# Dense attention in a graph network: ScalarE computes the bent part of two heads, GpSimd one addition a tile, with 64-column sources and the next block's rows made ahead

**Trace summary.** One profiled execution on the slowest core, in us unless ns is written; L12 is line 12 of the kernel. 1 busy time (PEld: TensorE's weight loads), 2 busy tenths in 40 slices (PEclk: granted clock), 3 DMA queues, 4 the chain that ended last, 5 costly groups with the idle time before them and its releaser, 6 DMA issues.

```text
span 5353.2 us, 59295 instructions
## 1 busy us (share of the span) xinstructions
PE 3959.0 (74%) x16446; PEld 1625.1 (30%) x16446; DVE 3659.4 (68%) x8171; ACT 2686.5 (50%) x6283; POOL 3375.4 (63%) x2568
## 2 busy tenths in 40 slices
PE   6999786666666666666666666666659999986899
PEld 3444343111111121111112111111127777653444
DVE  8999794776677656777775677777767777775311
ACT  5887404555445444455553454555547776665200
POOL 0000123999889868898985898899947777773000
PEclk9999895766676666677675667676769999997899
DMA  4444641111111101111111011111016767663466
GB/s 155 158 155 155 231 161 54 40 55 39 39 39 39 59 19 39 39 39 58 39 39 39 19 59 39 39 39 39 19 44 225 244 229 246 235 221 118 165 240 220
DMA packets 387474, 552.26 MB, mean 103 GB/s; under 512 B 23781, under 2 KB 358021, under 8 KB 386922
## 3 DMA queue, kind: packets, MB, share of 16 engines
q1 hardware_dynamic: 358114, 494.48, 26.5%
q0 software_dynamic: 23024, 48.93, 3.2%
q10 hardware_dynamic: 6040, 5.35, 0.3%
HBM read 352.81 MB, written 195.86 MB: 102 GB/s over the span
## 4 chain that ended last, share of the span: by engine, by line
POOL 44%; PE 20%; DVE 11%; DMA 5%; issue 5%; ACT 4%; SPq 1%; POOLq 0%; DVEq 0%; ACTq 0%
POOL pick L712 23%; POOL pick L715 17%; PE quad L1076 6%; POOL big L732 4%; DMA big<-table_d,src_win 3%; PE psZ L1270 2%; PE psH L1200 2%; PE psL L1270 2%; DVE big L1951 2%; DMA src_bc<-pe_src_d 1%; DVE pick L1829 1%; PE quad L1398 1%; DVE big L1821 1%; PE quad L1242 1%; DVE Z L1810 1%
## 5 line engine op out<-in xcount | busy, mean ns | idle before, releaser
L712 POOL TENSOR_SCALAR pick<-big,pick 128x400 f32<-128x400 f32 x1200 | 1520.3, 1279 | 456.3 <-ACT big L851 233.7
L1270 PE MATMUL psL<-pick,big 128*33 128x400 f32 x2400 | 763.3, 727 | 894.9 <-DVE pick L1829 894.9
L715 POOL TENSOR_TENSOR pick<-pick,big 128x800 f32<-128x800 f32 x600 | 1127.5, 1879 | 50.1
L892 ACT ACTIVATE quad<-big,pick 128x400 f32<-128x400 f32 x1200 | 717.2, 598 | 741.1 <-DVE pick L1829 740.0
L1829 DVE SCALAR_TENSOR_TENSOR pick<-quad,big 128x400 f32<-128x400 f32 x1200 | 682.5, 569 | 556.4 <-ACT quad L892 556.2
L892 ACT ACTIVATE quad<-pick 128x400 f32<-128x400 f32 x1200 | 667.8, 589 | 622.1 <-POOL pick L715 583.9
L1270 PE MATMUL psZ<-big 128*33 128x400 f32 x2400 | 801.3, 760 | 118.1 <-DVE big L1829 117.2
L732 POOL DMA_INDIRECT big<-table_d,src_win x672 | 643.8, 958 | 282.5 <-issue 189.5
L1821 DVE SCALAR_TENSOR_TENSOR big<-quad,pick,big 128x400 f32<-128x400 f32 x1200 | 750.0, 625 | 24.1 <-PE quad L1218 23.9
L1829 DVE SCALAR_TENSOR_TENSOR big<-quad,big 128x400 f32<-128x400 f32 x1200 | 628.6, 566 | 0.6 <-ACT quad L892 0.6
L1270 PEld LDWEIGHTS psL<-pick,big 128*33 128x33 f32 x2400 | 106.0, 130 | 1532.7 <-DVE pick L1829 1358.9
(11 more groups left out here) (361 smaller groups left out, 6061.1 us busy)
## 6 DMA issues: line engine op xcount, KB each, us to landing
big<-A_d SPq DMA_DIRECT2D x17, 6400.0 KB, 19.4
rows_d<-big SPq DMA_DIRECT2D x112, 896.0 KB
A_d<-big SPq DMA_DIRECT2D x396, 200.0 KB, 1.9
big<-A_d SPq DMA_DIRECT2D x24, 2600.0 KB, 9.7
big<-A_d SPq DMA_DIRECT2D x24, 2400.0 KB, 9.3
big<-A_d SPq DMA_DIRECT2D x32, 1600.0 KB, 11.6
big<-table_d,src_win POOLq DMA_INDIRECT x672
src_bc<-pe_src_d SPq DMA_DIRECT2D x56, 64.0 KB, 5.6
```

The lines of the kernel that those rows point to most:

```text
L712: ins = pool.tensor_scalar(soft[n % MOVING][h], row_v[J % 2][:, 4 + h, :], s_all[:, 3, t, h:h + 1], None, ALU.max)
L715: pool.tensor_tensor(soft_2[n % MOVING], soft_2[n % MOVING], row_v[J % 2][:, 0:2, :].rearrange("p r i -> p (r i)"), ALU.add).then_inc(bent ...
L892: nc.scalar.activation(psE[k % 2], soft[n % MOVING][h], ACT.Exp, bias=s_all[:, 0 if h < 2 else 2, t, h:h + 1]).then_inc(soft_rdy, 1)
L1270: ins = nc.tensor.matmul(acc[a][64 * k:64 * k + HC, 0:CH], xs_1[:, t, 2 * a + k, :], soft[n % MOVING][2 * a + k], start=(t == 0), stop=(t ...
```

**Starting point.**

| what | value |
|---|---|
| median of 3 runs | 5348.53 us |
| the profiled execution, its own time | 5354.98 us |
| its span | 5353.2 us |
| busy PE / DVE / ACT / POOL | 74% / 68% / 50% / 63% |
| mean granted TensorE clock | 0.789 |
| reciprocals of the 24 blocks, first to last start | 1028.7 to 3935.6 us |

**Reference program.**

```python
def _gat_layer(h, src, dst, Ws, Wd, a_s, a_d, bias):
    xs = (h @ Ws).reshape(N, H, C)
    xd = (h @ Wd).reshape(N, H, C)
    alpha_s = jnp.sum(xs * a_s, axis=-1)
    alpha_d = jnp.sum(xd * a_d, axis=-1)
    e = jax.nn.leaky_relu(alpha_s[src] + alpha_d[dst], 0.2)
    emax = jax.ops.segment_max(e, dst, num_segments=N)
    ex = jnp.exp(e - emax[dst])
    denom = jax.ops.segment_sum(ex, dst, num_segments=N)
    alpha = ex / (denom[dst] + EPS)
    out = jax.ops.segment_sum(xs[src] * alpha[:, :, None], dst, num_segments=N)
    return out.reshape(N, H * C) + bias
```

**Patch.** In the new kernel GpSimd does only the addition for heads 0 and 1. ScalarE makes the bent part of these heads with a Relu and a bias (`half_bend`), two tiles ahead, in four slots (A_SLOTS) of their own. The exponential of each head has a bank by the list 0, 1, 2, 2, and the order of VectorE's operations in a tile changes. The source features are laid out so that each matmul has 64 columns, 32 of features and 32 of ones, so the sums come out on 32 partitions; the four matmuls of `shares` and the copies to `ev` go, and `totals` and `divide` read PSUM by head. Each block's accumulation opens with a matmul that writes the epsilon. The rows of the next block start at tile 16 and use one bank, in three steps in place of two.

GpSimd, then ScalarE:

```diff
@@ -706,13 +715,8 @@
                 J, t = n // NT, n % NT
                 if t == 0:
                     pool.wait_ge(row_rdy, H * J + 2)
-                if n >= MOVING:
-                    pool.wait_ge(summed, n - MOVING + 1)
-                for h in range(2):
-                    ins = pool.tensor_scalar(soft[n % MOVING][h], row_v[J % 2][:, 4 + h, :], s_all[:, 3, t, h:h + 1], None, ALU.max)
-                ins.then_inc(bent_p, 1)
-                pool.wait_ge(bent_p, 2 * n + 1)
-                pool.tensor_tensor(soft_2[n % MOVING], soft_2[n % MOVING], row_v[J % 2][:, 0:2, :].rearrange("p r i -> p (r i)"),
+                pool.wait_ge(half_a, 2 * n + 2)
+                pool.tensor_tensor(soft_2[n % A_SLOTS], soft_2[n % A_SLOTS], row_2[J % 2],
                                    ALU.add).then_inc(bent_p, 1)
 
             pool.wait_ge(table_out, 16 * NB)
@@ -847,22 +851,44 @@
@@ -847,22 +851,44 @@
 
                 act.wait_ge(row_ps, H * J + h + 1)
                 if h < 2:
-                    nc.scalar.mul(row_v[J % 2][:, 4 + h, :], psR[h % 2], 1.0 - NEG_SLOPE)
-                nc.scalar.mul(row_v[J % 2][:, h, :], psR[h % 2], NEG_SLOPE).then_inc(row_rdy, 1)
+                    nc.scalar.mul(row_8[J % 2][h], psR, 1.0 - NEG_SLOPE)
+                to = row_2[J % 2][:, CH * h:CH * h + CH] if h < 2 else row_2v[J % 2][h - 2]
+                nc.scalar.mul(to, psR, NEG_SLOPE).then_inc(row_rdy, 1)
 
             def layer_rows(g, J):
 
-                act.wait_ge(share_rdy, J + 1)
+                act.wait_ge(share_rdy, 4 * (J + 1))
                 nc.scalar.activation(feat[(g + 1) % 2][:, CH * (J % NCH):CH * (J % NCH + 1)], share, ACT.Relu if g < 2 else ACT.Identity,
                                      bias=gat_bT[:, g:g + 1]).then_inc(out_rdy, 1)
 
-            def move_sums(J):
+            def totals(J):
 
                 act.wait_ge(summed, NT * (J + 1))
-                if J:
-                    act.wait_ge(share_ps, J)
-                for at in (0, 64):
-                    nc.scalar.copy(ev[at:at + HC, 0, :], psL[at:at + HC, 0:CH]).then_inc(ev_rdy, 1)
+                for h in range(H):
+                    total = (C, 2 * C)[h % 2]
+                    ins = nc.scalar.copy(share[C * h:C * h + C, :], acc[h // 2][total:total + C, 0:CH])
+                ins.then_inc(totals_rdy, 1)
+
+            def half_bend(n, h):
+
+                J, t = n // NT, n % NT
+                if t == 0:
+                    act.wait_ge(row_rdy, H * J + 1 + h)
+                if n >= A_SLOTS:
+                    act.wait_ge(summed, n - A_SLOTS + 1)
+                nc.scalar.activation(soft(n, h), row_8[J % 2][h], ACT.Relu, bias=s_all[:, 1, t, h:h + 1]).then_inc(half_a, 1)
+
+            def exponent(n, h):
+
+                if h == 0:
+                    act.wait_ge(bent_p, n + 1)
+                elif h >= 2:
+                    act.wait_ge(bent_v, 2 * n + h - 1)
+                if h < 3 and n:
+                    act.wait_ge(weight_rdy, H * n + (-3, -2, 0)[h])
+                if h == 3:
+                    act.wait_ge(weight_rdy, H * n + 3)
+                nc.scalar.activation(psE[h], soft(n, h), ACT.Exp, bias=s_all[:, 2, n % NT, h:h + 1]).then_inc(soft_rdy, 1)
 
             act.wait_ge(spilled, 16)
             act.wait_ge(cross_ps, 1)
@@ -871,7 +897,10 @@
                     if g == 0 and t % 4 == 0 and t // 4 < 7:
                         keep_batch(1, t // 4)
                     act.wait_ge(xs_ps, NT * g + t + 1)
-                    nc.scalar.copy(xs_1[:, t, :, 0:C], psY[t % 2][:, 0:D].rearrange("p (h c) -> p h c", h=H)).then_inc(xs_rdy, 1)
+                    for k in range(2):
+                        ins = nc.scalar.copy(xs_1[:, t, :, 2 * C * k:2 * C * k + C],
+                                             psY[t % 2][:, 0:D].rearrange("p (a h c) -> p h a c", a=2, h=2)[:, k, :, :])
+                    ins.then_inc(xs_rdy, 1)
                 act.wait_ge(lev_rdy, 2 * g + 1)
                 nc.scalar.activation(lev, lev, ACT.Exp, scale=STEEP * 0.6931471805599453).then_inc(xs_rdy, 1)
                 for c in range(NCH):
@@ -879,23 +908,27 @@
                     if c == 0:
                         for h in range(H):
                             near_row(J, h)
+                        for n in range(NT * J, NT * J + 2):
+                            half_bend(n, 0)
+                            half_bend(n, 1)
                     for t in range(NT):
                         n = NT * J + t
-                        for h in range(H):
-                            k = H * n + h
-                            if h == 0:
-                                act.wait_ge(bent_p, 2 * n + 2)
-                            elif h >= 2:
-                                act.wait_ge(bent_v, 2 * n + h - 1)
-                            if k >= 2:
-                                act.wait_ge(weight_rdy, k - 1)
-                            nc.scalar.activation(psE[k % 2], soft[n % MOVING][h], ACT.Exp,
-                                                 bias=s_all[:, 0 if h < 2 else 2, t, h:h + 1]).then_inc(soft_rdy, 1)
-                        if c and t == 4:
+                        ahead = c < NCH - 1 or t < NT - 2
+                        exponent(n, 0)
+                        exponent(n, 1)
+                        exponent(n, 2)
+                        if ahead:
+                            half_bend(n + 2, 0)
+                        exponent(n, 3)
+                        if ahead:
+                            half_bend(n + 2, 1)
+                        if c and t == 0:
+                            totals(J - 1)
+                        if c and t == 2:
                             layer_rows(g, J - 1)
-                        if c < NCH - 1 and 20 <= t < 20 + H:
-                            near_row(J + 1, t - 20)
-                    move_sums(J)
+                        if c < NCH - 1 and 19 <= t < 19 + H:
+                            near_row(J + 1, t - 19)
+                totals(NCH * g + NCH - 1)
                 layer_rows(g, NCH * g + NCH - 1)
 
             for b in range(NB + 1):
```

TensorE:

```diff
@@ -1192,24 +1225,26 @@
                     pe.wait_ge(a_part[k % RING], 16 * (k // RING + 2))
                 pe.wait_ge(lev_rdy, 2 * g + 2)
                 if J:
-                    pe.wait_ge(out_rdy, J - 1 if J % NCH else J)
                     pe.wait_ge(row_rdy, H * J)
-                nc.tensor.matmul(psS[0:H, 0:CH], w_att[:, g, D + H:D + 2 * H], feat[g % 2][:, CH * (J % NCH):CH * (J % NCH + 1)],
-                                 start=True, stop=True)
                 for t in range(NT):
-                    ins = nc.tensor.matmul(psH[:, 0:CH].rearrange("l (b w) -> l b w", w=W), lev[:, t, :, :].rearrange("p h k -> p (h k)"),
+                    ins = nc.tensor.matmul(psR.rearrange("l (b w) -> l b w", w=W), lev[:, t, :, :].rearrange("p h k -> p (h k)"),
                                            marks_of(J, t), start=(t == 0), stop=(t == NT - 1))
                 ins.then_inc(lev_ps, 1)
 
             def top_rows(J):
-                pe.wait_ge(near_rdy, 2 * J + 1)
-                nc.tensor.matmul(psH[0:H, 0:CH], of_head[:], bits, start=True, stop=True).then_inc(lev_ps, 1)
+                pe.wait_ge(near_rdy, 3 * J + 1)
+                nc.tensor.matmul(psR[0:H, :], of_head, bits, start=True, stop=True).then_inc(lev_ps, 1)
+
+            def own_rows(g, J):
+                pe.wait_ge(near_rdy, 3 * J + 2)
+                nc.tensor.matmul(psR[0:H, :], w_att[:, g, D + H:D + 2 * H], feat[g % 2][:, CH * (J % NCH):CH * (J % NCH + 1)],
+                                 start=True, stop=True).then_inc(lev_ps, 1)
 
             def spread_row(J, h):
-                pe.wait_ge(near_rdy, 2 * J + 2)
-                if h >= 2:
-                    pe.wait_ge(row_rdy, H * J + h - 1)
-                nc.tensor.matmul(psR[h % 2], to_all[:, h, :], v_4, start=True, stop=True).then_inc(row_ps, 1)
+                pe.wait_ge(near_rdy, 3 * J + 3)
+                if h:
+                    pe.wait_ge(row_rdy, H * J + h)
+                nc.tensor.matmul(psR, to_all[:, h, :], v_4, start=True, stop=True).then_inc(row_ps, 1)
 
             def keep_rows(J):
                 for h in range(2):
@@ -1217,16 +1252,7 @@
                         pe.wait_ge(bent_v, 2 * NT * J - 1 + h)
                     nc.tensor.matmul(psV[h], to_all[:, 2 + h, :], v_4, start=True, stop=True).then_inc(near_ps, 1)
 
-            def shares(J):
-
-                pe.wait_ge(ev_rdy, 4 * (J + 1))
-                for a in range(2):
-                    nc.tensor.matmul(psS[:, 0:CH], spread[0:64 + HC, a, :], ev[0:64 + HC, a, :], start=(a == 0), stop=(a == 1))
-                for a in range(2):
-                    ins = nc.tensor.matmul(psH[:, 0:CH], spread[0:64 + HC, 2 + a, :], ev[0:64 + HC, a, :], start=(a == 0), stop=(a == 1))
-                ins.then_inc(share_ps, 1)
-
-            pe.wait_ge(sel_rdy, 3)
+            pe.wait_ge(sel_rdy, 2)
```

(161 more changed lines are left out.)

**Predicted.** The prediction took GpSimd, with two maxima and an addition a tile, to bound the kernel. From 5348.5 us it took 432 us for faster tiles and added 60 us for block ends: about 4976 us, range 4800 to 5140.

**After the run.** New time over old: 0.9834, so faster.

The new kernel takes 5259.75 us, the median of 4 runs (5253.92 to 5262.19), against 5348.5 us, the median of 4 runs of the kernel before: a ratio of 0.9834, interval 0.9817 to 0.9851. It is faster by 89 us, where 372 us were forecast, and lies outside the range of 4800 to 5140 us.

The account below looks back on a forecast made before the run.

Parts of the forecast that it names:

- The direction: Whole kernel: faster by over 0.2% was given 0.93, within 0.2% 0.02, slower 0.05.
- GpSimd bounds the stretch: Dense-attention target blocks: GpSimd's two maxima and one addition take 4.47 us a tile, about 2,680 us over 600 tiles.
- VectorE and ScalarE would then pace the tiles: Tiles inside a block: the order in which these two take turns is the next bound, about 3.75 us a tile.
- 432: Tiles inside the blocks: 0.72 us saved on each of 600 tiles, 432 us.
- The sum behind 3.75: One tile: exponential 0.60, two products, bend, product, then exponential and bend of about 0.5 each, about 3.75 us.
- TensorE would stay below: TensorE's matmuls in a tile: 1.55 us for two heads, 3.1 us a tile; 64 columns need no longer than 33.
- I charge 2.5 us more a block, 60 us for 24: Block ends: levels' operations, reciprocal and copies lose GpSimd's cover, though four shares matmuls go; 60 us added.

**Why the prediction was wrong.**

The forecast was 4976 us, the measured time 5259.75. The direction, the engine that is relieved and the order of the new handovers were right. One term failed, what the ends of the blocks cost once GpSimd no longer covers them. Another, the time of a tile, was a little too small. A block here is 25 tiles of sources against 400 targets; its ends are the preparation of the next block's rows and the division of the finished block.

- That GpSimd bounds the stretch, at 4.47 us for each of 600 tiles, held. With its two maxima put back into the new kernel the time returned to 1.0031 of the kernel before.
- That VectorE and ScalarE would then pace the tiles, through the fourth exponential waiting for the third product in a shared bank and the bend ahead of the next exponential, held. The chain of waits shows this order. The size forecast was 3.75 us, measured 3.87. So the tiles gave 360 us (600 x 0.60) and not 432. The sum behind 3.75 was loose: with the full durations of the rows that it cites (0.60, two products of 0.57, a bend of 0.63, a product of 0.57, and 0.5 twice) it comes to 3.94, and 3.75 needs some 0.54 us for each of VectorE's four operations. In the new chain these four took 2.12 us together (1.09, 0.54 and 0.49). With this miss alone the forecast would have been 5048 us, inside the range.
- That TensorE would stay below, with 64 columns no longer than 33, held nearly: four matmul instructions took 0.89 or 1.60 us, against 0.87 or 1.55 before, 2 to 3% longer, and TensorE did not become the pace.
- "I charge 2.5 us more a block, 60 us for 24": this is the step that failed. The forecast named the loss of cover, but gave no working for its size. The ends of a block rose from 10.6 us (122.4 less 25 x 4.47) to 22.9 us (119.7 less 25 x 3.87), 12.3 us more. It has two parts. The preparation of the next block's rows costs 15.7 us in the new kernel (119.7 to 104.0 when it is done once a layer in place of once a block) and 10.6 us in the old (122.4 to 111.8). The division and its copies cost 7.2 us in the new one (what is left of 104.0 beside 25 tiles; 6.6 of it stand in the timeline between the last product of one tile and the first of the next) and nothing in the old, whose block without the preparation takes exactly 25 tiles of GpSimd. Each occurs at 21 ends: 107 and 151 us are given back, 258 us in place of 60.

Together that is 360 - 107 - 151 = 102 us. In the two traces the last division starts at 3935.6 and at 3836.2 us, 99 us earlier; the rest of the kernel took 1417.6 and 1421.3 us, and the medians differ by 89.

The main cause of the small gain is thus that the ends had been paid for by GpSimd's slowness. This is shown by the new kernel with GpSimd's maxima put back in place of ScalarE's bends: the same ends cost 11.0 us a block there and 22.9 us in the new kernel. With GpSimd as the pace, VectorE stood idle for 1.37 us in a tile that waited for GpSimd, and made good a stop at 3.35 us a tile, while GpSimd went on working into its slots. The cover was partial at the preparation, where GpSimd itself stood 4.95 and 5.54 us for want of a free slot, and whole at the division, across which it did not idle at all. In the new kernel the stopped engines are the pace, and there is nothing to catch up with.

The design of the new ends is not the cause as a whole: at the old pace of tiles they cost 11.0 us against 10.6. But its two parts moved against each other. At that pace GpSimd stood 6.6 us at the new preparation and 3.7 us at the new division, where it had stood 10.5 us and nothing. How much the old ends would have cost at the new pace was not tried.

Nor is the load of TensorE the cause: with VectorE's three steps of the rows one tile later (and TensorE's spread rows and ScalarE's copies behind them) and all the work kept, the kernel took 0.9561 of the time before, a block 112.7 us, 7.0 less. VectorE no longer stood 3.12 us twice, and the first wait fell from 5.51 us in most blocks (7.9 in two of 21) to 3.6, at results that TensorE was only then making. The forecast read the ends as operations to add up; it did not look where VectorE stood idle at them in the trace before (7.38 and 3.07 us), which was there to see.

What stays open: of the 15.7 us, 8.7 remain with the steps one tile later. In the trace of that run the tile with the wait for `levels` is 4.1 us longer than a tile inside the block, the tile of the last step 2.1 us, and the four tiles in which ScalarE copies the rows 2.4 us together. Which of these another order would remove was not tried, nor was the division at another tile.

**What to carry to other kernels.**

Before an engine is relieved, list every wait of the next engines in the stretch and ask how much of each the slow engine was covering. Each one can turn from free, or partly free, into a cost, and at a period of 25 tiles a stop of 7 us is worth 0.3 us a tile. Try a consumer's step in its in-order queue a tile behind the producer's: here that alone took another 141 us. And look at more than one block before a wait is quoted: in the new kernel VectorE's wait for `levels` was 7.9 us in two blocks and 5.51 us in the other 19.

**What the hardware showed.**

Some of VectorE's operations with source and destination both in SBUF stretch when they meet GpSimd's addition. The 128x400 step after the one that reads `levels` (SBUF to SBUF, a single tensor input) took 0.37 us in the new kernel (mean 369 ns of 22, none beside a GpSimd instruction). In the kernel before it took 1.44 to 1.92 us in the 19 blocks in which it ran beside an addition of GpSimd, and 0.38 and 0.40 us in the two in which it ran beside a maximum. One instance of it, VectorE and then GpSimd:

```profile
1588.36 1.92 DVE L1803 TENSOR_SCALAR lane_x<-lane_x 128x400 f32<-128x400 int32 x1
```

```profile
1588.19 1.87 POOL L715 TENSOR_TENSOR pick<-pick,big 128x800 f32<-128x800 f32 x1
```

GpSimd's addition ended at 1590.06 us and VectorE's step at 1590.28, as if it had run behind it. The same happened to a 4x400 step with one SBUF input in the run with VectorE's steps one tile later (1.62 us in place of 0.35, from 2264.86 us on, beside a GpSimd addition from 2264.38 to 2266.26). It happened, too, to the 4x400 subtraction with two inputs in SBUF, which took 0.56 us in all blocks but two of the kernel before. In those two it started 0.17 us after an addition had, and took 2.14 us:

```profile
1227.29 2.14 DVE L1811 TENSOR_TENSOR Z<-Z,lane_x 4x400 f32<-4x400 f32 x1
```

```profile
1227.12 1.88 POOL L715 TENSOR_TENSOR pick<-pick,big 128x800 f32<-128x800 f32 x1
```

The reciprocal did not stretch, though it is SBUF to SBUF as well: it took 2.65 us in all 24 blocks of the kernel before, 21 of them beside GpSimd. The products and bends, which read one operand from PSUM, kept 0.57 us and 0.62 us in both kernels, with GpSimd busy 90% of the stretch or 39%. The Trainium skill, "SBUF — State Buffer", section "SBUF: two separate sides", says that VectorE and GpSimd share one pair of ports as an exclusive lock, held for the whole instruction, and that it concerns VectorE's two-port modes and its operations with two SBUF inputs (the latter against a GpSimd instruction that reads SBUF). These traces agree: an operation with two SBUF inputs took 2.14 against 0.56 us, and the step with one SBUF input 1.92 against 0.37 us. That the latter ran in a two-port mode is inferred, as no trace names the mode.

A reading of 32 partitions is no shorter than one of 128: the four products of the new division took 0.57 us each, as the single one on 128 partitions did before, so splitting it by head cost three more of them.
